# A three-stage graph kernel in float32: order of the rounds of its second stage, steps of its reciprocal roots, and unread products on TensorE

### What is the reference?

```python
def _L0(features, src, dst, edge_weight, W1, W2, b1, b2):
    aggregated = segment_sum(features[src] * edge_weight[:, None], dst, 100000)
    act = lambda x: leaky_relu(x, negative_slope=0.2)
    out = act(features * aggregated @ W1 + b1) + act(aggregated @ W2 + b2)
    return out * rsqrt(maximum(sum(out * out, axis=1), 1e-12))

def _ffn(h, W1, b1, W2, b2):
    return gelu(gelu(h @ W1 + b1, exact) @ W2 + b2, exact)

def _L1(x, edges, edge_weights, ...):
    messages = _ffn(x[edges[1]], W1p, b1p, W2p, b2p) * edge_weights[:, None]
    agg = segment_sum(messages, edges[0], 100000)
    out = _ffn(concatenate([x, agg], axis=1), W1u, b1u, W2u, b2u)
    return out * rsqrt(maximum(sum(out * out, axis=-1), 1e-12))

x = layernorm(x + _L0(x, src, dst, edge_weight, ...))     # eps 1e-5
x = layernorm(x + _L1(x, stack([src, dst]), edge_weight, ...))
```

### What was edited?

The output products of a window, and all that follows them, run one round later on each engine, so that they read leaky rows of the round before; the orders of the four loops change with it. The box ring has 7 buffers and not 6, and there is one more round. `roots` has nine steps and not twelve: one guard for both rows, the seed, a four-step and a three-step refinement. TensorE gets `keep_warm`: three 128-column products each round that nobody reads.

```diff
-                SB, SY, SW, SM = 6, 4, 3, 3
+                SB, SY, SW, SM = 7, 4, 3, 3
...
+                eps = sb("eps", [P, 2, R], F32, c)
...
-                ROUNDS = NWIN + 6
+                ROUNDS = NWIN + 7
...
+                        def keep_warm(i):
+                            pe.wait_ge(nt_in, i + 1)
+                            pe.wait_ge(gelu1, i + 1)
+                            for _ in range(3):
+                                pe.matmul(ffn[:, 0:P], ident[:, :], ident[:, :], start=True, stop=True)
...
                         for t in range(ROUNDS):
+                            of(t, 3, outputs, 0)
                             of(t, 2, products, 2)
-                            of(t, 4, turn_neighbours)
-                            of(t, 2, outputs, 0)
-                            of(t, 5, turn_back)
-                            of(t, 2, outputs, 1)
-                            of(t, 4, first_product)
+                            of(t, 3, outputs, 1)
+                            of(t, 5, turn_neighbours)
                             of(t, 1, turn, 0)
                             of(t, 1, turn, 1)
                             of(t, 1, products, 0)
+                            of(t, 6, turn_back)
                             of(t, 1, turn, 2)
+                            of(t, 5, first_product)
                             of(t, 1, products, 1)
-                            if 2 <= t <= 3:
+                            if 2 <= t <= 4:
                                 idle_work(8)
-                            of(t, 4, second_product)
+                            of(t, 5, second_product)
+                            of(t, 5, keep_warm)
...
                         for t in range(ROUNDS):
-                            of(t, 5, second_gelu)
+                            of(t, 6, second_gelu)
                             of(t, 2, slope, 2)
-                            of(t, 3, square_centred)
-                            of(t, 4, neighbours_in)
-                            of(t, 5, take)
-                            of(t, 2, square)
+                            of(t, 4, square_centred)
+                            of(t, 3, square)
+                            of(t, 5, neighbours_in)
                             of(t, 1, evict, 0)
-                            of(t, 4, first_gelu)
                             of(t, 1, evict, 1)
                             of(t, 1, slope, 0)
+                            of(t, 6, take)
                             of(t, 1, evict, 2)
+                            of(t, 5, first_gelu)
                             of(t, 1, slope, 1)
...
-                        def roots(t):
-                            at = slice(0 if t - 2 < NWIN else 1, 2 if t >= 3 else 1)
-                            v, r = v2[t % 2], root[t % 2]
-                            if t >= 3:
-                                dve.wait_ge(summed_y, t - 2)
-                                dve.tensor_scalar(v[:, 1, :], v[:, 1, :], LN_EPS, None, ALU.add).then_inc(guarded, 1)
-                            if t - 2 < NWIN:
-                                dve.wait_ge(summed_o, t - 1)
-                                dve.tensor_scalar(v[:, 0, :], v[:, 0, :], L2_EPS, None, ALU.max).then_inc(guarded, 1)
-                            dve.wait_ge(guarded, min(t - 1, NWIN) + max(t - 2, 0))
-                            v, r = v[:, at, :], r[:, at, :]
-                            a, b, e, u = (m[:, at, :] for m in mid)
+                        def roots(u):
+                            at = slice(0 if u - 2 < NWIN else 1, 2 if u >= 3 else 1)
+                            if u >= 3:
+                                dve.wait_ge(summed_y, u - 2)
+                            if u - 2 < NWIN:
+                                dve.wait_ge(summed_o, u - 1)
+                            v, r = v2[u % 2][:, at, :], root[u % 2][:, at, :]
+                            a, b, e, q = (m[:, at, :] for m in mid)
+                            link(dve.scalar_tensor_tensor(out=v, in0=v, scalar=L2_EPS, in1=eps[:, at, :], op0=ALU.max, op1=ALU.add))
                             link(dve.tensor_scalar(r.bitcast(I32), v.bitcast(I32), -0.5, float(RSQRT_SEED), ALU.mult, ALU.add))
-                            for _ in range(3):
-                                link(dve.scalar_tensor_tensor(out=a, in0=r, scalar=-0.5, in1=v, op0=ALU.mult, op1=ALU.mult))
-                                link(dve.tensor_tensor(b, a, r, ALU.mult))
-                                link(dve.scalar_tensor_tensor(out=r, in0=b, scalar=1.5, in1=r, op0=ALU.add, op1=ALU.mult))
+                            link(dve.tensor_tensor(a, v, r, ALU.mult))
+                            link(dve.tensor_tensor(b, a, r, ALU.mult))
+                            link(dve.scalar_tensor_tensor(out=e, in0=b, scalar=-10.0 / 3.0, in1=b, op0=ALU.add, op1=ALU.mult))
+                            link(dve.scalar_tensor_tensor(out=q, in0=e, scalar=5.0, in1=r, op0=ALU.add, op1=ALU.mult))
+                            link(dve.scalar_tensor_tensor(out=a, in0=q, scalar=-27.0 / 1024.0, in1=v, op0=ALU.mult, op1=ALU.mult))
+                            link(dve.tensor_tensor(b, a, q, ALU.mult))
+                            link(dve.scalar_tensor_tensor(out=r, in0=b, scalar=0.5625, in1=q, op0=ALU.add, op1=ALU.mult))
...
+                        dve.memset(eps[:, 0, :], 0.0)
+                        dve.memset(eps[:, 1, :], LN_EPS).then_inc(eps_set, 1)
+                        dve.wait_ge(eps_set, 1)
                         for t in range(ROUNDS):
+                            of(t, 3, sum_outputs)
+                            if 3 <= t < NWIN + 4:
+                                roots(t - 1)
+                            of(t, 3, scale)
+                            of(t, 1, leak, 0)
+                            of(t, 1, leak, 1)
+                            of(t, 3, add_rows)
+                            of(t, 4, normalize)
+                            for q in range(3):
+                                of(t, 0, multiply, q)
+                            of(t, 1, leak, 2)
+                            of(t, 3, sum_centred)
                             of(t, 5, weight)
                             of(t, 5, sum_runs)
-                            of(t, 2, sum_outputs)
-                            if 2 <= t < NWIN + 3:
-                                roots(t)
-                            of(t, 2, scale)
-                            of(t, 1, leak, 0)
-                            of(t, 3, normalize)
-                            of(t, 1, leak, 1)
-                            of(t, 2, add_rows)
-                            of(t, 1, leak, 2)
-                            for q in range(3):
-                                of(t, 0, multiply, q)
-                            of(t, 2, sum_centred)
```

More of the change, by code:

```diff
@@ L676, in second_edges @@
                     "multiplied", "turned", "turned_in", "z_up", "sloped", "leaked", "o_up"))
-                squared, summed_o, squared_y, summed_y, guarded, chain, scaled, added, normed = (sem(f"{q}1") for q in (
-                    "squared", "summed_o", "squared_y", "summed_y", "guarded", "chain", "scaled", "added", "normed"))
+                squared, summed_o, squared_y, summed_y, eps_set, chain, scaled, added, normed = (sem(f"{q}1") for q in (
+                    "squared", "summed_o", "squared_y", "summed_y", "eps_set", "chain", "scaled", "added", "normed"))
                 nt_up, nt_in, mixed, gelu1, mixed2, gelu2, weighted, summed, turned_back, taken, preset = (sem(f"{q}1") for q in (
                     "nt_up", "nt_in", "mixed", "gelu1", "mixed2", "gelu2", "weighted", "summed", "turned_back", "taken", "preset"))
-                ROUNDS = NWIN + 6
+                ROUNDS = NWIN + 7
                 def wide(t):
```

### What does the profiler show before the change?

The page is one execution under the profiler, slowest core; times in us unless marked ns, Lnnn a source line. Parts: engine busy times, 40 slices in busy tenths (PEclk is TensorE's granted clock), DMA queues, the critical chain, the costliest instruction groups (busy, mean ns, idle before and its releaser), DMA issues. The chain is left out here.

```text
span 3154.5 us, 36046 instructions
## 1 busy us (share of the span) xinstructions
PE 2109.2 (67%) x10223; PEld 1622.8 (51%) x10223; DVE 2319.1 (74%) x5189; ACT 1202.6 (38%) x2142; POOL 2142.3 (68%) x1774
## 2 busy tenths in 40 slices
PE   1155445444555443888878888778887788679997
PEld 1144444444444332566556666566655666446554
DVE  8898887887787741667776677776777767648888
ACT  1221121121111000444444444444444444369887
POOL 7778888888888887455555555555555555359888
PEclk9985555555555555877777777777777777689999
DMA  9776666766665554544444444444444444146665
GB/s 223 178 160 124 130 120 116 132 117 117 130 117 96 90 93 77 148 119 118 120 118 130 122 117 120 119 128 123 118 120 119 127 125 108 48 158 219 217 218 171
DMA packets 766515, 413.74 MB, mean 131 GB/s; under 512 B 490376, under 2 KB 722232, under 8 KB 766320
## 3 DMA queue, kind: packets, MB, share of 16 engines
q1 hardware_dynamic: 666528, 334.43, 40.0%
q0 software_dynamic: 99792, 77.01, 14.7%
HBM read 231.31 MB, written 179.98 MB: 130 GB/s over the span
## 5 line engine op out<-in xcount | busy, mean ns | idle before, releaser
L369 PE MATMUL sums<-xg,weigh 128*128 128x64 f32 x1960 | 418.3, 406 | 556.2 <-DVE weigh L467 270.8
L749 POOL DMA_INDIRECT state<-ms,sorted_sidx x391 | 378.6, 968 | 570.3 <-ACT ms L899 469.5
L369 PEld LDWEIGHTS sums<-xg,weigh 128*128 128x128 f32 x1960 | 404.5, 316 | 586.4 <-DVE weigh L467 325.2
L325 POOL DMA_INDIRECT table<-ms,sidx x391 | 615.2, 1574 | 126.5 <-issue 117.4
L798 PE MATMUL o_p<-cenz,leaky 128*128 128x65 f32 x2352 | 453.2, 368 | 160.7 <-DVE leaky L946 160.7
L798 PEld LDWEIGHTS o_p<-cenz,leaky 128*128 128x128 f32 x2352 | 439.1, 284 | 185.2 <-DVE leaky L946 185.2
L736 POOL DMA_INDIRECT box<-table,sorted_dst x391 | 440.0, 1125 | 127.0 <-issue 118.3
L312 POOL DMA_INDIRECT xg<-in_x,node_src x391 | 383.1, 980 | 119.9 <-issue 107.6
L969 DVE TENSOR_REDUCE v<-sq_o 128x12 f32<-128x780 f32 x98 | 94.7, 966 | 396.6 <-ACT sq_o L873 396.6
L788 PE MATMUL z_p<-turned_s,wz 128*128 128x512 f32 x588 | 361.0, 699 | 33.3 <-DVE leaky L946 29.3
L419 ACT ACTIVATE ms<-sums 128x256 f32<-128x256 f32 x98 | 37.5, 383 | 747.2 <-DMA table<-ms,sidx 677.7
(11 more groups left out here) (136 smaller groups left out, 3835.0 us busy)
## 6 DMA issues: line engine op xcount, KB each, us to landing
box<-table SPq DMA_DIRECT2D x97, 768.0 KB, 5.2
table<-rows SPq DMA_DIRECT2D x97, 512.0 KB, 3.7
pair<-state SPq DMA_DIRECT2D x97, 512.0 KB, 4.0
run<-runs SPq DMA_DIRECT2D x196, 128.0 KB, 5.3
xin<-in_x SPq DMA_DIRECT2D x97, 256.0 KB, 4.4
state<-y SPq DMA_DIRECT2D x97, 256.0 KB, 5.4
out<-y SPq DMA_DIRECT2D x97, 256.0 KB, 2.2
table<-zeros SPq DMA_DIRECT2D x24, 1024.0 KB
```

Source lines behind the costliest of these rows:

```text
L325: pool.indirect_dma_start(out=table[:, :], out_offset=bass.IndirectOffsetOnAxis(ap=sidx[:, i:i + 1], axis=0), in_=ms[k % MR][:, b, :], in_ ...
L369: last = pe.matmul(sums[k % 2][:, a * D:(a + 1) * D], block_of(k, b)[:, a * P:(a + 1) * P], xg[:, k * WT + b, :], start=b == a, stop=b == ...
L749: pool.indirect_dma_start(out=state[:, :], out_offset=bass.IndirectOffsetOnAxis(ap=sorted_sidx[:, of:of + 1], axis=0), in_=ms[k % SM][:, b ...
```

### How long did it take before?

| | us |
|---|---|
| time before, median of 3 runs | 3157.45 (3156.09 to 3159.45) |
| the profiled execution: its own time | 3156.26 |
| the profiled execution: its span | 3154.5 |
| busy in the span: TensorE (PE) | 2109.2 (67%) |
| busy in the span: VectorE (DVE) | 2319.1 (74%) |
| busy in the span: ScalarE (ACT) | 1202.6 (38%) |
| busy in the span: GpSimd (POOL) | 2142.3 (68%) |

### Faster or slower?

The edit saved 12.1% of the run time.

The kernel after takes 2776.18 us, the median of 8 runs (2775.09 to 2776.51), against 3156.65 us for the kernel before in the runs beside it. The ratio is 0.8793, with a 95% interval of 0.8783 to 0.8803.

A forecast was written before the change was run, and what follows sets the result against it. VectorE, about 10.4 us with gaps, with GpSimd and TensorE close behind, was taken to give 11.8 us a round: 97 rounds x 3.3 us = 320 us less, 12 us for one more round, about 2850, with clock dips 2865 us, range 2795 to 2985.

The forecast's parts named there:

- The mechanism: Second stage, before VectorE's row sum: output products reading leaky rows a round old remove most of the 4.09 us wait.
- The slack of the new order: From scale to next row sum: about 7 us of VectorE work, behind which about 5 us of products and squares fit.
- the size of the new round: Second stage: 11.8 us a round against 15.12, as three engines within 1 us of each other wait on each other.
- the root steps: VectorE's small root steps: twelve become nine, saving three times about 0.2 us a round.
- a clock that would still fall now and then: TensorE in the second stage: occasional lower clock makes about 2850 us into 2865 us.
- the additional round: One more round for the shift: 12 us added.
- TensorE's clock: Second stage: clock mostly up with less idle time; TensorE about 9 us a round plus about 0.6 us of unread products.
- The strongest way to be slower: TensorE at the lower clock throughout: 16.6 us a round, about 3300 us; chance of slower 0.03.

### Why was the prediction wrong in its size?

**The mechanism, right.** The forecast said that VectorE stood 4.09 us a round before the row sum because leaky rows, output products, square, sum, roots and scale formed one ring inside a round, and that reading leaky rows a round old would open it. That is the main cause: with the one-round shift and its loop orders, but the old twelve-step roots and no unread products, the kernel took 2813.85 us against 3155.15 us, 341 of the 380 us, and VectorE's waits of 376.2 us between 1300 and 2700 us of before became 3.1 us in 750 us. The slack of the new order was also read rightly: about 7 us of VectorE's work were set against 5 us of products and square, and the trace has 6.65 us against 4.70 us; the square is ready 1.95 us early.

**The step that failed: the size of the new round.** The forecast had VectorE at 10.0 us of work plus 0.4 us of gaps, and then wrote "Three engines within 1 us of each other will wait on each other: I take 11.8 us a round." The 1.4 us added there had no row behind it, only the nearness of the engines' busy times (9.6 us for TensorE, 10.35 for GpSimd). Measured were 10.62 us, of which 10.16 us work and 0.46 us gaps, and VectorE waited for another engine nowhere in the steady rounds. 1.18 us too many over 97 rounds are 114 us, more than the whole error of 89 us. The engines were as near to each other as forecast (9.24 us for TensorE, 10.3 us for GpSimd), and yet in these rounds no chain between them closed: TensorE's results were ready before they were asked for, and GpSimd had windows in hand. The sum held the nearly right round already, 10.4 us; what it lacks to 10.62 us is mostly the root steps, which saved half of what was forecast.

**The term that was missing: the end of the stage.** By the steady round alone, 97 x 4.50 us less one more round of 10.6 us, the gain should have been 426 us; it was 380 us. Near the end VectorE waited 52.9 us for gathered rows. The quota of 0.975 of a window per round eats up a lead of about two windows. With four gathers behind each scatter, as many as a round uses, these waits vanished and the kernel took 2717.83 us, 58 us less. The kernel before had no such wait in its rounds: it issued 32 gathers ahead and spread 359 over the 91 rounds, 0.986 of a window each, so about 0.7 of its two windows was left at the end. The seventh box buffer raised the number issued ahead to 36 and left the divisor alone, and so slowed the quota. By luck the missed loss covers a part of the error at the round. The forecast took 3.3 us a round where 4.50 us came, 116 us too little, added 15 us for a clock that would still fall now and then, and had 1.4 us too many for the additional round; less the 46 us of gain that did not come, that is 87 of the 89 us between forecast and measurement.

**The root steps, right sign, half the size.** Three steps at about 0.2 us were taken as 0.6 us a round. With the shift in place the nine steps were worth 32 us, 0.33 us a round. The step count was right and two refinement steps brought about 0.22 us each, but the saved guard brought nothing: the two guards of before ran back to back in 0.33 us, and the new one alone waits for the row sum. Put into the kernel before, without the shift, they brought 21 us, as VectorE then waited for the first leaky quarter in 37 rounds, 14.8 us in all, behind a product at the lower clock.

**TensorE's clock, right, and not the unread products' doing.** The forecast expected the clock mostly up and about 9 us of products plus 0.6 us; it is 1.00 and 9.24 us, of which the unread ones are 0.83 us. The unread products add little: without them the clock was 0.95 and the kernel took 2782.0 us, 6 us more, at the edge of what can be told. The clock for its own sake was measured too: nine unread products in the idle time of the kernel before held it at 1.00 and brought 137 us (3018.49 us), with VectorE still waiting 2.67 us a round. The clock's 137 us and the shift's 341 us don't add, as the kernel after has both and gained 380 us with the root steps; with the shift the clock is 0.93 even without unread products. The strongest way to be slower, TensorE at 1.2 GHz throughout at 16.6 us a round, did not come: the low clock of before came with two idle stretches of TensorE in each round (1.58 and 1.43 us in the round that was read). It went when both were filled with unread products, and mostly also with the shift, which leaves one of 1.66 us.

### What carries over to other kernels?

When one engine waits at one place in each round, write down the closed chain through that place and compare it with the engine's own busy time; if a value can be taken from the round before, the new round can come down to the busiest engine's work and its gaps (here 10.16 + 0.46 us), and a surcharge for engines that are close to each other needs a chain that closes, or it is a guess. When a change adds a buffer or a round of lag, work out again every quota that counts from them, to the last round: a quota a little below what a round uses costs nothing until the lead is gone, and then every round. Read the last rounds apart from the steady ones. Unread work on TensorE paid where the slow products lay on the chain that binds (137 us), and next to nothing behind slack (6 us).

### What did the runs show of the hardware?

In the round of before that was read, TensorE stood idle 1.58 us before the first half of the output products and 1.43 us before the turning back; behind the second stretch the granted clock was 0.50, that is 1.2 GHz, for 3.90 us, and over the 1400 us from 1300 to 2700 us it was 0.73 in the mean. With unread products in these two stretches it was 1.00 through the whole round. In after, with the three unread products, TensorE is busy 9.24 of 10.62 us and the clock holds at 1.00 for 750 us; without them 0.95. The Trainium skill, "TensorE: Matmul & The Clock Gate", Part 1, says that the array runs at half clock when it has been idle and at full clock when busy; the trace agrees, with 0.50 behind the idle stretches of before and 1.00 where TensorE had work in them. What tips the clock, these runs don't tell: with the shift and neither new roots nor unread products, TensorE stood idle 1.66 and 0.60 us in a round of 10.9 us, the first stretch as long as those of before, and the granted clock was 1.00 in that round and 0.93 over 750 us.

A VectorE step on 24 elements takes 183 ns and one on 768 elements 948 to 958 ns, so most of a small step does not depend on its size, and in a chain each starts 0.215 us after the one before. The Trainium skill, "VectorE: DVE Perf Modes", section on the TRN2 errata, gives (N + 151) / 0.96 ns for a float32 operation on two tensors. By this formula the estimates are 182 ns for 24 and 957 ns for 768 elements. The trace agrees at both sizes, with 183 ns and 948 to 958 ns.

GpSimd's time for the same transfer is not one number: gathers fell from 1146 to 1016 ns and scatters rose from 968 to 1042 ns when the round became shorter, the pair from 2114 to 2058 ns. Why was not tried.
